# ScalarE issues half of the relative-term stores of a second attention from its own queue

**Profiler page.** How to read it: one execution, slowest core, us unless ns; L and a number is a source line. 1 busy time by engine, 2 the same in 40 slices (tenths; PEclk the granted TensorE clock), 3 DMA queues, 4 the chain that set the end, 5 groups by cost and what they waited for, 6 DMA issues and landing times.

```text
span 715.2 us, 17800 instructions
## 1 busy us (share of the span) xinstructions
PE 700.5 (98%) x7769; PEld 560.0 (78%) x7769; DVE 628.7 (88%) x515; ACT 487.2 (68%) x696; POOL 506.8 (71%) x285
## 2 busy tenths in 40 slices
PE   8999999999999999999999999999999999999988
PEld 7787887888888888888888888888667667878776
DVE  6888999999999999999999999999996467977795
ACT  5578768686776867777686777768653446735682
POOL 2663989999999999999999999996894020054400
PEclk9999999999999999999999999999999999999999
DMA  8411010101101010110101011010003799621101
GB/s 329 149 50 38 22 61 2 60 2 60 60 2 60 2 60 1 60 60 2 61 1 61 6 55 60 1 60 1 2 1 119 237 363 372 246 105 60 60 1 60
DMA packets 15934, 53.93 MB, mean 75 GB/s; under 512 B 1905, under 2 KB 2417, under 8 KB 12529
## 3 DMA queue, kind: packets, MB, share of 16 engines
q1 hardware_dynamic: 15856, 52.80, 20.7%
HBM read 42.38 MB, written 10.42 MB: 74 GB/s over the span
## 4 chain that ended last, share of the span: by engine, by line
PE 76%; DVE 15%; ACT 4%; issue 3%; DMA 2%; POOL 0%; SPq 0%; DVEq 0%; POOLq 0%; ACTq 0%
PE ps L478 20%; PE ps L501 19%; PE ps L522 8%; PE ps L545 7%; PE ps L400 3%; DVE extra L1574 3%; DVE extra L1603 2%; DVE s_buf L1596 2%; DVE ps L1603 2%; PE ps L599 2%; PE ps L456 2%; PE ps L411 2%; PE ps L879 2%; PE ps L392 2%; PE ps L748 1%
## 5 line engine op out<-in xcount | busy, mean ns | idle before, releaser
L1417 POOL TENSOR_TENSOR s_buf<-s_buf,r_all 128x1024 f32<-128x1024 f32 x92 | 195.1, 2159 | 2.4 <-DVE r_all L1616 2.4
L1071 ACT COPY s_buf<-ps 128x1024 f32<-128x1024 f32 x128 | 123.2, 1015 | 31.2 <-PE ps L522 31.2
L1087 ACT ACTIVATE s_buf<-s_buf 128x1024 f32<-128x1024 f32 x128 | 133.8, 1063 | 7.8 <-DVE s_buf L1596 7.8
L1574 DVE TENSOR_REDUCE extra<-s_buf 128x128 f32<-128x2048 f32 x48 | 109.3, 2277 | 4.6 <-ACT s_buf L1071 4.6
L1596 DVE TENSOR_TENSOR s_buf<-s_buf,ps 128x2048 f32<-128x2048 f32 x48 | 106.9, 2283 | 0.5
L1384 POOL TENSOR_TENSOR v_buf<-v_buf,extra 128x512 f32<-128x512 f32 x64 | 80.9, 1296 | 7.9 <-ACT v_buf L1063 7.9
L1603 DVE TENSOR_REDUCE ps<-s_buf 128x128 f32<-128x4096 f32 (+1 forms) x16 | 67.6, 4227 | 15.3 <-ACT s_buf L1087 15.3
L1063 ACT COPY v_buf<-ps 128x512 f32<-128x512 f32 x64 | 37.6, 587 | 63.9 <-PE ps L501 63.1
L522 PEld LDWEIGHTS ps<-q_t,k_t 32*128 32x128 f32 x2048 | 63.0, 186 | 18.7 <-issue 17.3
L522 PE MATMUL ps<-q_t,k_t 32*128 32x128 f32 x2048 | 75.1, 283 | 0.2
L1603 DVE TENSOR_REDUCE extra<-s_buf 128x128 f32<-128x2048 f32 x32 | 72.9, 2277 | 0.9 <-ACT s_buf L1087 0.9
(11 more groups left out here) (275 smaller groups left out, 1483.0 us busy)
## 6 DMA issues: line engine op xcount, KB each, us to landing
rel_scratch<-blocks SPq DMA_DIRECT2D x32, 286.0 KB, 7.8
extra<-in_ctxT SPq DMA_DIRECT2D x8, 1024.0 KB, 4.9
s_buf<-rel_scratch SPq DMA_DIRECT2D x7, 1114.0 KB, 9.3
raw<-in_ctxT SPq DMA_DIRECT2D x7, 1024.0 KB, 4.9
s_buf<-in_Wv SPq DMA_DIRECT2D x2, 1024.0 KB, 9.9
raw<-in_Wq SPq DMA_DIRECT2D x2, 1024.0 KB, 7.1
extra<-in_EvRel SPq DMA_DIRECT2D x1, 2048.0 KB, 11.9
extra<-rel_scratch SPq DMA_DIRECT2D x1, 1114.0 KB, 8.5
```

What stands on the lines that cost most here:

```text
L1071: copy(piece(t, 2 * w + u).rearrange("p e (u n) -> p (e u) n", u=2), ps[:, 2 * u:2 * u + 2, :]).then_inc(s["s_evac"], 1)
L1087: nc.scalar.activation(piece(t, p), piece(t, p), ACT.Exp).then_inc(s["exp_done"], 1)
L1417: pool.tensor_tensor(part, part, spread(r_all, 4), ALU.mult).then_inc(s["attn_pool"], 1)
L1574: nc.vector.tensor_reduce(m_ps if k == 0 else m_next[:, k % 2, :], over_pairs(t, 2 * k, 2), AX.XY, ALU.max).then_inc(s["max_done"], 1)
```

**Timings so far.**

| what | before |
|---|---|
| the three runs | 715.65, 715.69 and 719.79 us |
| span of the profiled execution, beside the median time of 715.69 us | 715.2 us |
| TensorE busy | 700.5 us, 98% |
| VectorE busy | 628.7 us, 88% |
| ScalarE busy | 487.2 us, 68% |
| GpSimd busy | 506.8 us, 71% |

**Computes.**

```python
q, k, v = (proj(Wq), proj(Wk), proj(Wv))          # 16 heads of 32
a_q, a_k, a_v = Eq[rel], Ek[rel], Ev[rel]          # rel = clip(l - m, -64, 64) + 64
content = jnp.einsum('bhld,bhmd->bhlm', q, k)
rel_k = jnp.einsum('bhld,lmd->bhlm', q, a_k)
rel_q = jnp.einsum('bhmd,lmd->bhlm', k, a_q)
pos_pos = jnp.einsum('lmd,lmd->lm', a_q, a_k)
attn = jax.nn.softmax((content + rel_k + rel_q + pos_pos) * scale, axis=-1)
out = jnp.einsum('bhlm,bhmd->bhld', attn, v) + jnp.einsum('bhlm,lmd->bhld', attn, a_v)
```

**Modification.** The stores of rounds 2 and 3 of every four move to ScalarE's queue, each behind a copy; the sync engine keeps the stores of rounds 0 and 1 and the loads, in a new order in which a load stands between the two stores of a pair. Each store still waits for the copy that filled its slot, and each load for the stores of its two rounds.

```diff
+        def rel_store(engine, n):
+            kind = n // 2 % 2
+            engine.wait_ge(s["rk_evac" if kind else "rq_evac"], n // 4 * 2 + n % 2 + 1)
+            first = (n // 4 + kind * C) * LG * GROUP + 4 * (n % 2) * GROUP
+            for side in range(2):
+                dst = bass.AP(scratch.tensor, first + side * GROUP, [[PITCH, SIDE], [2 * GROUP, 2], [1, ROWS]])
+                src = staged(n)[side * SIDE:(side + 1) * SIDE].rearrange("p g j w -> p g (j w)")
+                engine.dma_start(dst, src).then_inc(s[f"rel_out_{n % SLOTS}"], 16)
@@ sync engine
-            for n in range(4):
-                rel_store(n)
-            for u in range(C):
-                if u == 3:
-                    sp.wait_ge(s["lg_psum"], 1)
-                rel_load(0, u)
-                if u < C - 1:
-                    rel_store(4 * u + 4)
-                    rel_store(4 * u + 5)
-                rel_load(1, u)
-                if u < C - 1:
-                    rel_store(4 * u + 6)
-                    rel_store(4 * u + 7)
+            rel_store(sp, 0)
+            rel_store(sp, 1)
+            rel_load(0, 0)
+            rel_store(sp, 4)
+            rel_load(1, 0)
+            rel_store(sp, 5)
+            rel_load(0, 1)
+            rel_store(sp, 8)
+            rel_load(1, 1)
+            rel_store(sp, 9)
+            rel_load(0, 2)
+            rel_store(sp, 12)
+            rel_load(1, 2)
+            rel_store(sp, 13)
+            sp.wait_ge(s["lg_psum"], 1)
+            rel_load(0, 3)
+            rel_load(1, 3)
@@ ScalarE
             for hg in range(1, C):
                 relative(4 * hg - 2)
                 keys2(hg)
+                rel_store(act, 4 * hg - 2)
                 relative(4 * hg - 1)
+                rel_store(act, 4 * hg - 1)
                 queries2(hg)
             weight_hi(3)
             relative(14)
+            rel_store(act, 14)
             relative(15)
+            rel_store(act, 15)
             exp2(0)
```

More of the change, by code:

```diff
@@ L317, in weight_load @@
                 load(weight_raw(n), a[WEIGHTS[n][0]], "wodd_in" if n in (1, 3) else "wraw_in")
[L319 to L327, removed]
             def rel_load(kind, u):
```

**Forecast.** TensorE was taken to bound 553 to 613 us, each round waiting for ScalarE or VectorE to empty PSUM banks. 2.6 + 1.3 - 2.5 = 1.4 us slower gave 717.1 us, 8 times in 10 between 714.0 and 721.0.

**After the run.** The edit cost 1.6% of the run time.

| | before | after |
|---|---|---|
| median | 715.97 us (4 runs, 715.65 to 719.79) | 727.22 us (4 runs, 726.21 to 732.15) |
| ratio, 95% interval | | 1.0156 [1.0123, 1.019], 11.2 us slower (8.8 to 13.6) |
| span of the profiled execution | 715.2 us | 724.5 us, its own time 726.46 us |

The account below looks back on a forecast made before the run.

Parts of the forecast that it names:

- the sync engine's order: Sync engine's queue: its stores now stand behind loads waiting for ScalarE's stores; no cost charged, only no more gain counted on.
- the 2.5 us credit: TensorE's waits for round 14's copy (1.5 us) and the last logits' load (1.0 us) may end: 2.5 us back at most.
- ScalarE's issuing in the head groups: Store pair behind the keys copy makes the next round's copy 0.9 us late in three head groups: 2.6 us.
- The stores of rounds 14 and 15 ahead of the table load: After the last round, a pair ahead of the exponentials' table load delays the first exponential: 1.3 us.
- A second queue as relief: Stores leaving on a second queue may end TensorE's waits for transfers between 553 and 613 us: 2.5 us back at most.

**Why the prediction was wrong.**

The forecast was 717.1 us, within 714.0 to 721.0; the kernel took 727.22, 11.2 us slower than before (ratio 1.0156 [1.0123, 1.019]). The direction was right, the size was not.

**The main cause** has two parts of equal measured size. One is the sync engine's new order, in which the second of two stores (that of round 5, 9 or 13) stands behind a load that first waits for other stores to land: alone, with no issue on ScalarE, it made the kernel 5.2 us slower (1.0072 [1.0049, 1.0096]). The other is that ScalarE issues half of the stores, in line with its copies: alone, with the sync engine's stores side by side again, 5.2 us (1.0073 [1.0053, 1.0093]). They sum to 10.4 of 11.2 us; the rest is inside the intervals. The sizes add up, the places do not: the first wait of the changed kernel, 3.4 us for the store of round 5, is in neither of these two kernels. It came where the new order met a store of ScalarE (round 3) that landed late; with the order alone the waits came later, 3.8 us of ScalarE for the store of round 9 and 4.8 us of TensorE for a load.

**The step that failed: the sync engine's order was given no price.** The prediction saw that "the sync engine's own stores now stand behind loads that wait for ScalarE's stores", and used it only to limit the gain: it charged nothing, and took 2.5 us back from waits for transfers. In the changed kernel the store of round 5, whose slot was filled by 567.3 us, was issued at 572.07 behind such a load and landed at 583.7. ScalarE's copy of round 11 needs that slot and waited 3.37 us; TensorE stood still for 3.4 us and then ran from 586 to 588 at a granted clock of 0.50, the 1.2 GHz level. The stores of rounds 8 and 9 slid after it. All of ScalarE's waits for landed stores went from 1.9 to 9.7 us, and the 2.5 us credit became a charge: TensorE's waits for round copies rose from 1.5 to 5.7 us and its wait for the last load from 1.0 to 1.8. With only the store of round 5 put ahead of its load, the kernel took 722.87 us, and that wait and the low clock were gone from the trace. To see it beforehand, one writes down for each store when it is filled, when it can be issued, and when the round six later needs its slot; here 12 us from fill to need (567.3 to 579.3), less the 8 us that a store takes to land, leave 4 us. The new order used 4.8 us for standing in line, and issuing the store's two DMAs took 2.9 more.

**ScalarE's issuing in the head groups, 2.6 us forecast.** The mechanism was right: the keys copy, the store's two issues and the next round's copy follow each other, and TensorE waits for that copy. In the changed kernel it delayed TensorE by 0.32 and 0.29 us in two head groups, less than the 0.9 us forecast, because an issue took 0.62 us in the median on ScalarE and not the 0.88 us taken from the sync engine: the round's copy began 1.36 us behind the keys copy, 0.88 before, so it came 0.48 us late and not 0.9; in the third group the wait for the landed store covered it. But that small price did not last. Once the sync engine's stores were on time again, one of ScalarE's stores took up to 3.4 us to issue, and with the 12 issues in the head groups alone on ScalarE the kernel was 3.4 us slower (1.0047 [1.0029, 1.0065]). That this is near the forecast is in part luck: it rests on issues that grew to 3.1 us in this kernel, and it is what is left after the wait for the last load, 1.0 us, had gone. The issue time is no constant of the engine.

**The stores of rounds 14 and 15 ahead of the table load, 1.3 us forecast.** The place was right, and its size nearly so. With only these four issues moved to ScalarE the kernel was 2.9 us slower (1.0041 [1.0028, 1.0055]): issuing took 1.82 and 2.29 us, the table load of 1.28 us slid out of the time in which ScalarE waited for VectorE anyway, and TensorE waited 2.49 us for the copy behind the exponential, 0.77 before. That is 1.7 us. The rest of this loss the forecast had not: TensorE waited 1.92 us for a load that took 12.2 us to land, against 8.5 before, with ScalarE's two stores issued beside it.

**A second queue as relief.** The prediction hoped that stores which leave on a second queue end the waits. Between 553 and 613 us the transfers moved 318 GB/s before and 272 after, at 0.93 and 0.84 of the engines' time. In slices of 2 us, from 550 to 630 us, the highest rate was 475 GB/s before and 467 after: no more went through, and the gaps grew. The Trainium skill, "DMA: Bandwidth & Descriptors", section "Issuing engines are not separate DMA queues", says that starting DMAs on several engines "will only save the time on the sequencer it takes to initiate the DMA". By that rule only the sync engine's issue time could be won, and these rates agree with it. The section adds that this time is usually small beside the DMA itself; here a store's two issues held ScalarE for 1.2 to 3.4 us, beside the 6.7 us in the median from the issue of one DMA to its landing.

One side effect stays partly open. ScalarE's store of round 3 was issued at 562.72 to 564.1 us, after the first load had gone out at 562.57, and had landed only by 571.6; with everything on the sync engine it went ahead of that load and had landed by 567.7. That the load's 1114 KB held it up is argued from these times and was not isolated. It is this late landing that made the sync engine's next load, and with it the store of round 5, late in the changed kernel. A second queue on GpSimd, which would take the issues from ScalarE's copies, wasn't tried; so no run tells the cost of a second queue from that of ScalarE's issuing.

**What to carry to other kernels.**

An in-order queue that mixes stores with loads that wait for landings is a chain: price each reordering by the store's fill time, its new place behind the last wait ahead of it, its landing time, and the moment when its slot is needed. Issuing from an engine on or near the critical path costs the issue time where that engine has no slack, and that time is no constant: a round's store took 1.2 us to issue in one kernel and 3.4 in another, so it is priced with the longest that the trace shows. Look also at what slides behind the issues, here a table load that had been hidden, and at the loads that the moved stores now go out beside.

**What the runs showed of the hardware.**

- The time to issue a round's store (two DMAs, each of 64 partitions x 2 runs of 2288 bytes) went from 1.24 us to 3.4 us on ScalarE, with the longest single issue 2.76 us and the shortest 0.58 us; on the sync engine single issues took 0.57 to 2.61 us. How busy the DMA engines are at the moment does not tell them apart: in the changed kernel a store took 1.24 us at 579.28, in a stretch where the DMA share was 1.03. Nor is it an effect of ScalarE's queue alone: in the kernel with only the stores of rounds 14 and 15 moved, the sync engine took 3.89 us for three issues in a row from 584.14 us on, before ScalarE had issued any, and 2.18 us for the same three in the kernel before. The long ones came in the kernels whose sync engine had its stores and loads out earlier, so more was under way; that the amount under way holds up the issuer fits this, but no run isolates it.
- ScalarE issues a DMA while its copy still runs: the keys copy and the first issue behind it start at 579.27 and 579.28 us.
- A TensorE pause of 3.4 us was followed by a granted clock of 0.50 from 586 to 588 us. With the order alone changed, one of 4.8 us was followed by 0.50 from 614.9 to 618.6 (16 matmuls in 3.68 us, 1.97 at full clock), and with the sync engine's stores side by side and ScalarE's kept, one of 3.62 us by 0.50 from 604 to 608, in an execution that had 0.95 before the stage. A pause of 2.15 us in the changed kernel, up to 604.91, left the clock at 1.00. TensorE's busy time in the changed kernel is 1.4 us above that of the kernel before; this is what the first pause cost on top of itself.
